# Another order of projections, transposed-input loads and weight jobs in a linear-attention and gated feed-forward layer

**Profiler page.** The page is one execution under the profiler, slowest core; times in us unless marked ns, Lnnn a source line. Parts: engine busy times, 40 slices in busy tenths (PEclk is TensorE's granted clock), DMA queues, the critical chain, the costliest instruction groups (busy, mean ns, idle before and its releaser), DMA issues.

```text
span 1619.4 us, 19500 instructions; the slowest of 8 cores (1584.1 to 1619.4 us)
## 1 busy us (share of the span) xinstructions
PE 1520.3 (94%) x7024; PEld 683.7 (42%) x7024; DVE 744.0 (46%) x890; ACT 293.9 (18%) x350; POOL 258.9 (16%) x214
## 2 busy tenths in 40 slices
PE   4698987989989999999999999999999999999998
PEld 1243432434434444444444444444444444444443
DVE  3614333334464545546453554645355464534213
ACT  2232213212322200210220021022002102200210
POOL 0333434232322200110010011001001100100000
PEclk9799987879998999999999999999999999999999
DMA  7968787362197632532553264355336434432521
GB/s 198 267 191 220 228 234 211 99 191 46 40 220 245 210 97 78 191 129 79 158 180 95 77 218 131 78 157 181 93 81 218 130 79 156 152 96 79 168 78 52
DMA packets 100126, 236.17 MB, mean 146 GB/s; under 512 B 41152, under 2 KB 41152, under 8 KB 99520
## 3 DMA queue, kind: packets, MB, share of 16 engines
q1 hardware_dynamic: 100032, 234.91, 49.2%
HBM read 192.94 MB, written 33.55 MB: 140 GB/s over the span
## 4 chain that ended last, share of the span: by engine, by line
PE 86%; DMA 5%; DVE 3%; issue 2%; ACT 1%; SPq 1%; POOL 1%; DVEq 0%; POOLq 0%; ACTq 0%
PE ps L524 41%; PE ps L537 21%; PE ps L421 10%; PE ps L510 6%; PE ps L446 6%; DMA xt_stage<-xt 3%; DVE texp L657 1%; PE ps L461 1%; ACT texp L841 1%; DVE k_tm L659 1%; PE ps L498 1%; DMA w_stage<-wk 1%; DMA scr_gu<-wbf 1%; DMA x_f<-x 1%; POOL wbf L952 0%
## 5 line engine op out<-in xcount | busy, mean ns | idle before, releaser
L524 PE MATMUL ps<-ln1T,wgu 128*128 128x512 bf16 x3072 | 671.5, 380 | 7.8 <-DMA ln1T<-ln_bf 7.8
L524 PEld LDWEIGHTS ps<-ln1T,wgu 128*128 128x128 bf16 x3072 | 301.2, 98 | 372.5 <-issue 11.8
L537 PE MATMUL ps<-wd_sb,h_fm 128*128 128x512 bf16 x1536 | 335.1, 379 | 15.1 <-DVE h_fm L751 15.1
L874 ACT ACTIVATE silu_b<-ps,consts 128x512 bf16<-128x512 f32 x192 | 132.0, 687 | 880.7 <-PE ps L524 880.6
L751 DVE SCALAR_TENSOR_TENSOR h_fm<-ps,silu_b 128x512 bf16<-128x512 f32 x192 | 132.8, 692 | 337.5 <-ACT silu_b L874 337.5
L537 PEld LDWEIGHTS ps<-wd_sb,h_fm 128*128 128x128 bf16 x1536 | 149.7, 98 | 198.2 <-issue 18.8
L705 DVE RECIPROCAL z_f<-z_f 128x256 f32<-128x256 f32 x128 | 221.6, 1739 | 7.4 <-ACT z_f L865 7.4
L421 PE MATMUL ps<-wv_sb,xT 128*128 128x512 bf16 x512 | 129.8, 413 | 29.8 <-DVE k_tm L659 23.6
L968 POOL TENSOR_TENSOR q_fm<-q_fm,z_f 128x1024 bf16<-128x1024 bf16 x32 | 68.4, 2137 | 472.5 <-DVE z_f L705 472.5
L421 PE MATMUL ps<-wk_sb,xT 128*128 128x512 bf16 x448 | 110.7, 412 | 19.1 <-DVE xT L644 14.0
L974 POOL TENSOR_TENSOR stats<-stats,consts 128x1 f32<-128x1 f32 x64 | 35.0, 547 | 573.4 <-DVE stats L714 573.4
(11 more groups left out here) (50 smaller groups left out, 592.5 us busy)
## 6 DMA issues: line engine op xcount, KB each, us to landing
wgu<-scr_gu SPq DMA_DIRECT2D x192, 512.0 KB, 4.1
xt_stage<-xt SPq DMA_DIRECT2D x32, 512.0 KB, 9.8
x_f<-x SPq DMA_DIRECT2D x32, 512.0 KB, 6.8
out<-outb SPq DMA_DIRECT2D x32, 512.0 KB, 2.9
wst<-wgi SPq DMA_DIRECT2D x24, 512.0 KB, 7.9
wst<-wui SPq DMA_DIRECT2D x24, 512.0 KB, 7.9
scr_gu<-wbf SPq DMA_DIRECT2D x48, 256.0 KB, 8.7
wst<-wdi SPq DMA_DIRECT2D x24, 512.0 KB, 7.1
```

The costliest lines, as they stand in the source:

```text
L524: mm = e.matmul(out[:, gi * 512:(gi + 1) * 512], wgu[:, m % 4, gi * D + j * 128:gi * D + (j + 1) * 128], ln1T[:, j, :], start=(j == 0), st ...
L537: mm = e.matmul(out[:, hl * 512:(hl + 1) * 512], h_fm[:, m, c * 128:(c + 1) * 128], wd[:, m, hl * 512:(hl + 1) * 512], start=(m == 0), sto ...
L874: e.activation(silu_b[:, m % 2, :], ps[p][:, 0:512], AF.Silu, scale=consts[:, 2:3]).then_inc(act_silu, 1)
```

**Timings so far.**

| | us |
|---|---|
| median of three executions | 1601.0 (1600.94 to 1611.95) |
| the profiled execution, own time | 1620.91 |
| its span on the slowest core, core 3 | 1619.4 |
| spans of the eight cores | 1584.1 to 1619.4 |
| TensorE busy on core 3 | 1520.3 (94%) |
| VectorE busy on core 3 | 744.0 (46%) |
| mean granted TensorE clock, core 3 / core 0 | 0.962 / 0.984 |

**Reference program.**

```python
q = elu(x @ Wq.T) + 1; k = elu(x @ Wk.T) + 1; v = x @ Wv.T      # 16 heads of 64
KV = einsum('bshd,bshe->bhde', k, v)                            # over the sequence
out = einsum('bshd,bhde->bshe', q, KV) / (q . k.sum(seq) + 1e-6)
x = layernorm(x + out @ Wo.T)
h = silu(x @ wg.T) * (x @ wu.T)                                 # int32 weights / 127, hidden 3072
x = layernorm(x + h @ wd.T)
```

**Modification.** x^T gets four early buffers (in the room that the first A matrix takes later) for tiles 0, 2 and 3, and tile 1 uses two of the job buffers. From tile 2 on, the second half of the x^T of tile t+2 is loaded at the start of tile t and cast behind its K groups, and the first half of tile t+3 is loaded in the middle of tile t and cast behind its Q groups. The jobs are spread as 9, 9, 10, 6, 6, 7 over tiles 2 to 7, where they were twelve a tile over tiles 2 to 5. K groups of chunk 0 and the first V and Q groups wait for each part as they come to it. The Q groups of tiles 5 to 7 stand behind the last V group, with the A groups of the second sequence and the first O groups between them, singly; those of the first sequence are spread over K and Q of tile 4. In the feed-forward part, the first O chunk of the next tile stands ahead of the first D chunk, whose last four hidden blocks are waited for one by one. ScalarE and GpSimd follow the same order.

```diff
+        def xt_place(t, s):
+            if t in (0, 2, 3):
+                return xt_early[:, s, :], d_xe[s], 16 * (1, 0, 2, 3)[t]
+            if t == 1 and s >= 2:
+                return wst[:, s - 2, :], d_wst[s - 2], 16
...
+        def w_cast(n):
+            return (dve_w if n % 2 == 0 else act_w), n // 2 + 1
...
             def load_xt(t, s):
-                n = 4 * t + s
-                if n >= 2:
-                    e.wait_ge(dve_xt, n - 1)
-                e.dma_start(xt_stage[:, n % 2, :], xt_hbm[t, :, s * D:(s + 1) * D]
-                            ).then_inc(d_xt[n % 2], 16)
+                buf, sem, value = xt_place(t, s)
+                if t in (2, 3):
+                    e.wait_ge(dve_xt, (1 if t == 2 else 9) + s)
+                elif t == TPS and s < 2:
+                    e.wait_ge(dve_xt, 4 + s + 1)
+                elif t >= TPS:
+                    e.wait_ge(dve_xt, 4 * t + s - 1)
+                e.dma_start(buf, xt_hbm[t, :, s * D:(s + 1) * D]).then_inc(sem, 16)
...
             def load_w(n):
                 if n >= 8:
-                    if n % 2 == 0:
-                        e.wait_ge(dve_w, n // 2 - 3)
-                    else:
-                        e.wait_ge(act_w, n // 2 - 3)
+                    e.wait_ge(*w_cast(n - 8))
                 img = w_imgs[("wk", "wv", "wq")[n // 8]]
                 e.dma_start(w_stage[:, n % 8, :], img[:, (n % 8) * D:(n % 8 + 1) * D]
...
-            load_xt(2, 0)
-            load_xt(2, 1)
+            for s in range(4):
+                load_xt(2, s)
             for n in range(3):
-                job(n)
-            load_xt(2, 2)
-            load_xt(2, 3)
-            for n in range(3, 12):
                 job(n)
             for s in range(4):
                 load_xt(3, s)
-            n = 12
-            for t in range(2, NT - 2):
-                for c in range(CPT):
-                    load_xt(t + 2, c)
-                    if t > TPS:
-                        store_q(t - 1, c)
-                    for k in range(3):
-                        if n < JOB_WD + NSTG:
-                            job(n)
-                            n += 1
-            for c in range(NP):
-                store_q(5, c)
+            load_xt(4, 0)
+            load_xt(4, 1)
+            for n in range(3, 9):
+                job(n)
+            n = 9
+            for t in range(2, NT):
+                if t <= 5:
+                    load_xt(t + 2, 2)
+                    load_xt(t + 2, 3)
+                for k in range(3):
+                    job(n + k)
+                if t <= TPS:
+                    load_xt(t + 3, 0)
+                    load_xt(t + 3, 1)
+                elif t == TPS + 1:
+                    for p in range(NP):
+                        store_q(TPS, p)
+                for k in range(3, jobs_in(t)):
+                    job(n + k)
+                n += jobs_in(t)
             load_x(0, 0)
             load_x(0, 1)
-            job(59)
-            job(60)
+            for n in range(JOB_WD, JOB_WD + 3):
+                job(n)
+            for p in range(NP):
+                job(JOB_WD + 3 + p)
+                store_q(5, p)
+            job(63)
+            job(64)
+            for m in range(2):
+                load_slab(0, m)
             store_q(6, 0)
-            job(61)
-            store_q(6, 1)
-            job(62)
-            job(63)
-            store_q(6, 2)
+            job(65)
             transpose_ln1(0, 0)
             load_x(0, 2)
-            job(64)
-            job(65)
-            for m in range(4):
+            store_q(6, 1)
+            for m in range(2, 4):
                 load_slab(0, m)
-            store_q(6, 3)
+            job(66)
             transpose_ln1(0, 1)
             load_x(0, 3)
-            job(66)
+            store_q(6, 2)
             job(67)
             transpose_ln1(0, 2)
-            store_q(7, 0)
+            store_q(6, 3)
             job(68)
             transpose_ln1(0, 3)
             job(69)
-            for p in range(1, NP):
+            for p in range(NP):
                 store_q(7, p)
...
                 if t + 1 < NT:
                     for m in range(4):
                         load_slab(t + 1, m)
-                    store_out(t, 0)
                     transpose_ln1(t + 1, 0)
                     load_x(t + 1, 2)
+                    store_out(t, 0)
                     transpose_ln1(t + 1, 1)
                     load_x(t + 1, 3)
...
             def project(kind, t, c, w):
                 out, sem = claim(kind, t, c)
                 for j in range(NJ):
+                    if kind == "K" and c == 0 and j % 2 == 0:
+                        e.wait_ge(dve_xt, 4 * t + j // 2 + 1)
+                    if kind == "V" and t == 0 and c == 0:
+                        e.wait_ge(*w_cast(8 + j))
                     for hl in range(2):
                         mm = e.matmul(out[:, hl * 512:(hl + 1) * 512],
...
             def k_group(t, c):
-                if c == 0:
-                    e.wait_ge(dve_xt, 4 * (t + 1))
...
             def d_group(t, c):
                 out, sem = claim("D", t, c)
-                if c == 0:
-                    for m in range(NM - 4, NM):
-                        e.wait_ge(*freed("G", t, m))
+                if t == 0 and c == 0:
                     e.wait_ge(pool_w, JOB_WD + NM)
                 for m in range(NM):
+                    if c == 0 and m >= NM - 4:
+                        e.wait_ge(*freed("G", t, m))
                     for hl in range(2):
                         mm = e.matmul(out[:, hl * 512:(hl + 1) * 512],
...
             for t in range(2, NT):
                 for c in range(CPT):
                     k_group(t, c)
-                    if t == NT - 1 and c == 0:
+                    if t > TPS + 1 and c == 0:
                         kv(t - 1, 3)
                     if t == TPS:
-                        if c == 0:
-                            s_group(0)
-                        a_group(0, 2 * c)
-                        a_group(0, 2 * c + 1)
+                        a_group(0, c)
                 for c in range(CPT):
                     v_group(t, c)
                     if c:
                         kv(t, c - 1)
                     elif t >= TPS:
                         z_group(0, t - TPS)
-                if t < NT - 2:
+                if t <= TPS:
                     for p in range(NP):
                         q_group(t, p)
                         if p == 0:
                             kv(t, 3)
-
+                        if t == TPS - 1 and p == 2:
+                            s_group(0)
+                        if t == TPS:
+                            a_group(0, 4 + p)
+
+            q_group(5, 0)
+            kv(7, 3)
+            q_group(5, 1)
+            a_group(1, 0)
+            q_group(5, 2)
+            a_group(1, 1)
+            q_group(5, 3)
+            s_group(1)
+            a_group(1, 2)
             q_group(6, 0)
-            kv(7, 3)
+            a_group(1, 3)
+            o_group(0, 0)
+            a_group(1, 4)
             q_group(6, 1)
-            a_group(1, 0)
-            a_group(1, 1)
-            o_group(0, 0)
-            a_group(1, 2)
-            a_group(1, 3)
-            q_group(6, 2)
-            a_group(1, 4)
             a_group(1, 5)
             o_group(0, 1)
             a_group(1, 6)
+            q_group(6, 2)
             a_group(1, 7)
+            o_group(0, 2)
             q_group(6, 3)
-            s_group(1)
-            o_group(0, 2)
-            q_group(7, 0)
             o_group(0, 3)
-            for p in range(1, NP):
+            for p in range(NP):
...
                 q_fin(0, p)
+            for s in range(4):
+                cast_xt(3, s)
             for p in range(NP):
                 q_fin(1, p)
-                cast_xt(3, p)
+            cast_xt(4, 0)
+            cast_xt(4, 1)
             for t in range(2, NT):
                 for c in range(CPT):
                     k_fin(t, c)
-                    if t + 2 < NT:
-                        cast_xt(t + 2, c)
-                    if t == TPS and c == 0:
-                        zbd_fin(0)
+                if t + 2 < NT:
+                    cast_xt(t + 2, 2)
+                    cast_xt(t + 2, 3)
                 if t >= TPS:
                     for k in range(4):
                         recip(0, t - TPS, k)
-                if t < NT - 2:
+                if t <= TPS:
                     for p in range(NP):
                         q_fin(t, p)
                         if t == TPS - 1 and p == 1:
                             kvt_fin(0)
-            q_fin(6, 0)
+                    if t == TPS - 1:
+                        zbd_fin(0)
+                    cast_xt(t + 3, 0)
+                    cast_xt(t + 3, 1)
+            q_fin(5, 0)
             kvt_fin(1)
-            q_fin(6, 1)
-            out_fin(0, 0)
-            q_fin(6, 2)
-            out_fin(0, 1)
-            q_fin(6, 3)
```

(145 more changed lines are left out.)

**Estimate beforehand.** The prediction took TensorE to bound the kernel: 1601 less 48 us of waits and 8 of clock, plus 4 of new waits, gave 1549 us, range 1531 to 1576.

**Outcome.** New time over old: 0.956, so faster.

The changed kernel took 1536.84 us (median, 1535.01 to 1537.21) against 1606.47 us of the kernel before beside it (median of 1600.94, 1601.0, 1611.95 and 1772.53); the ratio is 0.956, with a 95% interval of 0.9515 to 0.9605.

A forecast was written before the change was run, and what follows sets the result against it.

The forecast's parts named there:

- Some 22 of the 27.8 us of waits for the finishing of K go: Projections: TensorE's waits for VectorE to finish K, which keeps a PSUM pair occupied, 27.8 us, were to shrink by some 22.
- Loads ahead of the jobs, casts taken out, jobs spread: Projections: x^T loads ahead of most jobs, no casts between K finishes, nine or ten jobs a tile; together some 22 us.
- The x^T wait of tile 1 shrinks by 5: Projections, tile 1: the 14.0 us wait for x^T shrinks by perhaps 5, as each K group starts on the cast part.
- the wait for the wv slabs by 3: Projections: TensorE's 6.3 us wait for the wv slabs was to fall by about 3 us.
- The output chunk ahead of the first down chunk brings 14: Feed-forward part: seven of eight waits for the last hidden block covered, the last chunk starting on older blocks; about 14 us.
- Four Q groups cover 4 us of the LayerNorm wait: Behind the last output chunk: four Q groups cover some 4 of the 7.8 us wait for the first transposed LayerNorm rows.
- new waits cost 4: New waits for x^T and the query staging buffers that tile 7 reuses at once were to cost perhaps 4 us.
- Fewer gaps give back 8 us of clock: TensorE's granted clock, 0.73 where it had idled and 0.81 after: fewer gaps were to give back 8 us.

**Why the prediction was right.**

The forecast was 1549 us within 1531 to 1576, and 1536.84 was measured. The main cause of the gain is the one it named first, and larger: TensorE no longer waits for VectorE to finish K in tiles 2 to 5. On the slowest core without a stretch at a granted clock of 0.81 (core 1 before, core 0 after) the span was 62.1 us shorter, of which 55.2 were idle time of TensorE, 30.4 of that between the first K group of tile 2 and the first gate-and-up group. There 33.8 us of waits for the finishing of K became 0.6. With the x^T loads in step with the jobs, twelve jobs a tile and the casts between the K finishes put back together in the changed kernel, 28.6 us of these waits came back on one such core (20.8 to 28.6 on four), and it took 1568.4 us.

- *Some 22 of the 27.8 us of waits for the finishing of K go.* Mis-sized, and the largest part of what the forecast lacked. On core 3, from which the forecast was made, 5.7 us were left, 5.0 of them the wait at tile 1 that had been put down to x^T before; so 27.1 went, nearly all of it. Core 1 had had more, 33.8 us, and lost 32.7. I had reckoned with less work in the queue, that is, with shorter waits; the loads, jobs, GpSimd's casts and K finishes formed a loop with a DMA of some 10 us in it, and once it is open next to nothing is left.
- *Loads ahead of the jobs, casts taken out, jobs spread: named as one cause.* Right together, but no single one of the three is needed: with any one of them put back alone the kernel took 1535.6 to 1537.5 us. Nor is one of them enough, as far as was run: fewer jobs alone in the kernel before brought about 19 us and left half of the waits, 16.7 of 33.5 us on core 1. The half tile of x^T that is cast ahead was never taken out alone, so its share stays open.
- *The x^T wait of tile 1 shrinks by 5, the wait for the wv slabs by 3.* Right: 14.0 became 9.4 us in three pieces on the same core, 6.3 became 2.7. VectorE still alternates there between K finishes and casts.
- *The output chunk ahead of the first down chunk brings 14.* Right: the 15.1 us of waits for hidden blocks are gone, and the feed-forward stage is 16.0 us shorter (14.7 of it idle time). It was not run alone.
- *Four Q groups cover 4 us of the LayerNorm wait; new waits cost 4.* The first came out on core 3, 7.8 to 3.8 us, by luck: no other core had waited so long, and over the eight cores the mean went from 4.6 to 3.3 us. The new waits, for a residual and for the query buffers, are 4.1 us on core 0 and 1.9 on core 1; none for x^T was added.
- *Fewer gaps give back 8 us of clock.* The size came near, but by luck, since the rows that it was read from show something else: TensorE's busy time fell by 5.2 us on core 0 and by 11.6 on core 1, neither of which had an 0.81 stretch in either profile. The 0.81 of core 3, in a stretch without idle time, is not what such gaps leave behind by themselves: cores 0 and 1 of that execution had the same kind of waits and ran 290 to 300 us at 1.00, and 41 us of idle time put into the changed kernel brought no 0.81 on any core that was profiled. Nor is it shown that gaps have no part in it: each 0.81 stretch in the profiles set in within some 10 us behind a wait of 5.5 to 6.3 us. What gaps do cost is the 1.2 GHz in and right behind them: a granted clock of 0.50 in a 12.7 us wait, and 1.00 again within some 5 us of its end. The Trainium skill, "TensorE: Matmul & The Clock Gate", section "What's actually happening", says that the array falls to 1.2 GHz when idle and that activity releases it; the 0.50 in the wait and the 1.00 behind it agree.

**What to carry to other kernels.**

When an engine waits, follow the chain until it comes back to the engine or line it started from: in a loop that holds a DMA, the latency is paid once a round. Here three cuts were made (loads issued earlier, casts moved behind the urgent work, fewer jobs a tile), each could be spared while the others stood, and the only one that was tried by itself gained half. Where parts cover for one another, undoing them one by one shows nothing; undo them together, too, and try each by itself in the kernel before. Before a low clock is put down to the kernel's gaps, look at a core that has the same gaps.

**What the runs showed of the hardware.**

The 0.81 was unexpected. In the profiled execution of before cores 2 and 3 had it from about 219 us to 381, and cores 0 and 1 of the same die not; on the other die all four cores had it from about 77 us to 238. Ten microseconds of core 3 and of core 0, both without idle time:

```profile
290.00:300.00 10.00, 10.00 (x52) 4.75 (x50) 1.65 (x2) 2.05 (x2) 0.00 (x0) 0.81 0.00 0
```

```profile
290.00:300.00 10.00, 10.00 (x48) 4.58 (x47) 5.55 (x7) 2.71 (x4) 0.78 (x1) 1.00 0.60 228
```

0.81 is neither of the two levels of 0.50 and 1.00, and a group of 16 matmuls takes 4.20 us in it instead of 3.45. On core 3 it set in some 9 us behind the end of a wait of 6.3 us, with the clock at 1.00 between:

```profile
210.00:214.00 4.00, 3.30 (x8) 1.17 (x9) 0.55 (x1) 0.00 (x0) 1.04 (x1) 0.50 1.00 245
216.00:218.00 2.00, 2.00 (x17) 1.17 (x16) 0.00 (x0) 1.02 (x1) 1.30 (x3) 1.00 0.98 246
220.00:222.00 2.00, 2.00 (x15) 1.16 (x14) 0.65 (x1) 1.02 (x1) 1.42 (x2) 0.81 0.94 326
```

It ended in the midst of dense work. All twelve such stretches of the profiles (six cores of before, four of the changed kernel with those three parts put back together, two of the kernel before with fewer jobs) begin like this, behind a wait of 5.5 to 6.3 us, while other cores come out of waits as long without it. The Trainium skill, "TensorE: Matmul & The Clock Gate", section "Seeing it yourself", tells of a current limit that takes a whole die to 13/16 of the clock when three of its cores run dense matmuls, and holds it while the load lasts. The value agrees (13/16 is 0.8125); the rest doesn't in this profile: on one die it took two cores only, it ended under load, and the feed-forward part ran at 1.00 on all eight cores. What sets it off stays open.
